# Output projection of three attentions: fp16 halves of the attended values and of the weights in place of fp32 operands

### What does this kernel compute?

```python
# attention 1 masks |i - j| > 64, attention 3 turns q and k by rotary tables
attn = jax.nn.softmax(scores, axis=-1)
out = jnp.einsum('bhqk,bhkd->bhqd', attn, V)
out = out.transpose(0, 2, 1, 3).reshape(b, s, D_MODEL)
return out @ Wo.T + bo
...
x = x + _L1_xattn_ref(_layernorm(x, axis=-1), ctx_1024, ctx_1024, ...)
```

### What does the change do?

The attended values are normalised into `att` as before, then split into an fp16 high half (VectorE) and an fp16 rest (GpSimd in attentions 2 and 3, VectorE in attention 1). Both halves are turned in fp16, copied out of PSUM in one ScalarE instruction, and multiplied with fp16 halves of 256 * `wo` in three products (high*high, high*low, low*high) for each of two contraction blocks. The halves of `wo` are made by three GpSimd instructions ahead of its loop, and TensorE waits for them (`wo_ready`) before its loop. The addition to X divides by 256. In attention 1, GpSimd's `add_bias` of batch n now comes ahead of the masking of batch n-1.

```diff
+        ident_h = t.sb("ident_h", [P, P], F16)
+        wo_scaled = t.sb("wo_scaled", [P, C, D])
+        wo_parts = t.sb("wo_parts", [P, 2, C, D], F16)
         att = t.sb("att", [P, HR, R, DH])
-        attT = t.sb("attT", [P, C, P])
+        att_parts = t.sb("att_parts", [P, 2, HR, R, DH], F16)
+        attT = t.sb("attT", [P, 2, C, P], F16)
+        ps_attT = ps_a[:, 0].bitcast(F16).rearrange("p (a c q) -> p a c q", a=2, c=C)
...
# TensorE, weigh_values
-                enough(pe, att_ready, n)
+                enough(pe, att_link, 2 * n)
# TensorE, turn_attended
-                for c in range(C):
-                    last = pe.transpose(ps_a[:, 0, c * P:(c + 1) * P], att[:, 2 * c:2 * c + 2].rearrange("p j r d -> p (j r d)"), ident[:])
+                for a in range(2):
+                    for c in range(C):
+                        last = pe.transpose(ps_attT[:, a, c], att_parts[:, a, 2 * c:2 * c + 2].rearrange("p j r d -> p (j r d)"), ident_h[:])
# TensorE, output
-                    last = pe.matmul(ps_a[:, 1], attT[:, c], wo[:, c], start=c == 0, stop=c == C - 1)
+                    for i, (x, w) in enumerate(SPLIT):
+                        last = pe.matmul(ps_a[:, 1], attT[:, x, c], wo_parts[:, w, c], start=(c, i) == (0, 0), stop=(c, i) == (C - 1, 2))
# TensorE, ahead of its loop
-            pe.wait_ge(w_in[WO], 16)
+            pe.wait_ge(wo_ready, 1)
# ScalarE
-                act.activation(attT[:], ps_a[:, 0].rearrange("p (c q) -> p c q", c=C), ACT.Copy).then_inc(attT_ready, 1)
+                act.activation(attT[:], ps_attT, ACT.Copy).then_inc(attT_ready, 1)
# VectorE, normalise
-                link = Links(dve, att_link, 1, n)
+                link = Links(dve, att_link, 2, n)
                 dve.wait_ge(sums_turned, n + 1)
                 dve.wait_ge(maxT_ready, min(n + 3, B))
                 link(dve.reciprocal(inv_sum[:], ps_sums[:, :, :, DH:DH + 1]))
+                enough(dve, att_ready, n)
+                link(dve.tensor_tensor(att[:], ps_sums[:, :, :, 0:DH], inv_sum[:].to_broadcast([P, HR, R, DH]), ALU.mult))
                 link.done()
                 enough(dve, att_turned, n)
-                dve.tensor_tensor(att[:], ps_sums[:, :, :, 0:DH], inv_sum[:].to_broadcast([P, HR, R, DH]),
-                                  ALU.mult).then_inc(att_ready, 1)
+                dve.tensor_copy(att_parts[:, 0], att[:]).then_inc(att_high, 1)
+                if windowed:
+                    dve.wait_ge(att_high, n + 1)
+                    dve.tensor_tensor(att_parts[:, 1], att[:], att_parts[:, 0], ALU.subtract).then_inc(att_ready, 1)
# VectorE, add_output
-                dve.tensor_tensor(t.X[:, n], t.X[:, n], ps_a[:, 1], ALU.add).then_inc(out_added, 1)
+                dve.scalar_tensor_tensor(t.X[:, n], ps_a[:, 1], 1.0 / W_SCALE, t.X[:, n], ALU.mult, ALU.add).then_inc(out_added, 1)
# GpSimd, after the casts of the queries and ahead of its loop
+            def output_weights():
+                pool.wait_ge(w_in[WO], 16)
+                pool.tensor_scalar(wo_scaled[:], wo[:], W_SCALE, None, ALU.mult).then_inc(wo_link, 1)
+                pool.wait_ge(wo_link, 1)
+                pool.tensor_copy(wo_parts[:, 0], wo_scaled[:]).then_inc(wo_link, 1)
+                pool.wait_ge(wo_link, 2)
+                pool.tensor_tensor(wo_parts[:, 1], wo_scaled[:], wo_parts[:, 0], ALU.subtract).then_inc(wo_ready, 1)
...
+            def attended_low(n):
+                pool.wait_ge(att_high, n + 1)
+                pool.tensor_tensor(att_parts[:, 1], att[:], att_parts[:, 0], ALU.subtract).then_inc(att_ready, 1)
...
+            output_weights()
+            for n in range(B + 2):
+                if n < B:
+                    add_bias(n)
+                if windowed and 1 <= n <= B:
+                    mask(n - 1, 0)
+                    mask(n - 1, 1)
+                if n >= 2 and not windowed:
+                    attended_low(n - 2)
```

More of the change, by code:

```diff
@@ L690, in attention @@
         pv_made, sumsT_ready, sums_turned = t.sem("pv_made"), t.sem("sumsT_ready"), t.sem("sums_turned")
-        att_link, att_ready = t.sem("att_link"), t.sem("att_ready")
+        att_link, att_high, att_ready = t.sem("att_link"), t.sem("att_high"), t.sem("att_ready")
+        wo_link, wo_ready = t.sem("wo_link"), t.sem("wo_ready")
         att_turned, attT_ready = t.sem("att_turned"), t.sem("attT_ready")
@@ L1101, in prepare_rest @@
                 dve.tensor_copy(ident_b[:], ident[:])
+                dve.tensor_copy(ident_h[:], ident[:])
                 dve.tensor_copy(slot_sel[:], slot_of_row[:].unsqueeze(2).to_broadcast([P, HR, P])).then_inc(made_consts, 1)
@@ L1243, in add_bias @@
                 if windowed:
-                    enough(pool, masked, 4 * n)
+                    enough(pool, masked, 4 * (n - 1))
                 pool.tensor_tensor(t.X[:, n], t.X[:, n], bo[:], ALU.add).then_inc(bo_added, 1)
@@ new lines, in attended_low, with mask @@
+            def attended_low(n):
+                pool.wait_ge(att_high, n + 1)
+                pool.tensor_tensor(att_parts[:, 1], att[:], att_parts[:, 0], ALU.subtract).then_inc(att_ready, 1)
+            def mask(n, pair):
+                pool.wait_ge(bo_added, min(n + 2, B))
+                pool.wait_ge(prob_ready, 2 * n + pair + 1)
+                for half in range(2):
+                    rows = slice(P // 2 * half, P // 2 * (half + 1))
+                    far = slice(P // 2 * (1 - half), P // 2 * (2 - half))
+                    heads = probT[rows, n % 2, 2 * pair:2 * pair + 2].rearrange("p r j q -> p (r j) q")[:, :, far]
+                    sign = 1 - 2 * half
+                    enough(pool, masked, 4 * n + 2 * pair + half)
+                    pool.affine_select(heads, heads, pattern=[[0, 2 * HR], [-sign, P // 2]], compare_op=ALU.is_ge, fill=0.0,
+                                       base=0, channel_multiplier=sign).then_inc(masked, 1)
```

### What does the profiler show before the change?

One profiled execution on the slowest core, in us unless ns is written; L12 is line 12 of the kernel. 1 busy time (PEld: TensorE's weight loads), 2 busy tenths in 40 slices (PEclk: granted clock), 3 DMA queues, 4 the chain that ended last, 5 costly groups with the idle time before them and its releaser, 6 DMA issues. The chain is left out here.

```text
span 1995.7 us, 40905 instructions
## 1 busy us (share of the span) xinstructions
PE 1803.9 (90%) x15928; PEld 1322.2 (66%) x15928; DVE 1473.1 (74%) x3017; ACT 1151.3 (58%) x1946; POOL 427.6 (21%) x484
## 2 busy tenths in 40 slices
PE   7959988897798999999999999997889798699997
PEld 6944456575366666666666777775667376698886
DVE  6986877666777777777777777668666777688885
ACT  3534884655355566666666666553653565387774
POOL 0000500360025422222000000001100210166564
PEclk9979999997899999999999999998999899799999
DMA  6120321002122222222100000004000402678884
GB/s 223 45 89 11 111 101 54 2 3 96 43 96 95 81 77 83 81 79 83 38 22 22 22 1 1 1 1 161 3 23 1 164 3 74 210 239 254 242 255 113
DMA packets 102399, 164.81 MB, mean 83 GB/s; under 512 B 14912, under 2 KB 75392, under 8 KB 101024
## 3 DMA queue, kind: packets, MB, share of 16 engines
q1 hardware_dynamic: 85696, 124.52, 18.4%
q0 software_dynamic: 16512, 37.68, 6.6%
HBM read 126.24 MB, written 38.03 MB: 82 GB/s over the span
## 5 line engine op out<-in xcount | busy, mean ns | idle before, releaser
L2792 PE MATMUL sl_ps_eo<-sl_w,sl_hT 128*128 128x256 f16 x3072 | 353.2, 273 | 0.8 <-DVE sl_hT L3086 0.7
L2769 PE MATMUL sl_ps_h<-sl_slot_inT,sl_w 128*128 128x512 f16 x1536 | 340.6, 380 | 6.6 <-ACT sl_h L2912 6.6
L2792 PEld LDWEIGHTS sl_ps_eo<-sl_w,sl_hT 128*128 128x128 f16 x3072 | 298.6, 98 | 35.8 <-DVE sl_hT L3086 1.3
L2912 ACT ACTIVATE sl_h<-sl_ps_h,sl_b1T 128x512 f32<-128x512 f32 x256 | 175.5, 687 | 178.2 <-PE sl_ps_h L2769 162.4
L2769 PEld LDWEIGHTS sl_ps_h<-sl_slot_inT,sl_w 128*128 128x128 f16 x1536 | 150.3, 98 | 184.4 <-ACT sl_h L2912 9.1
L3086 DVE TENSOR_TENSOR sl_hT<-sl_h,sl_hT 128x512 f16<-128x512 f32 x256 | 180.3, 706 | 94.6 <-ACT sl_hT L2915 90.2
L1152 DVE TENSOR_REDUCE at_neg_max<-at_ps 128x8 bf16<-128x1024 f32 x96 | 113.1, 1219 | 64.0 <-PE at_ps L857 64.0
L2289 PE MATMUL mo_ps_h<-mo_xgT,mo_w 128*128 128x256 f16 x1104 | 126.0, 275 | 2.6 <-issue 1.4
L2300 PE MATMUL mo_ps_eo<-mo_w,mo_hT 128*128 128x256 f16 x1104 | 124.3, 273 | 0.5 <-DVE mo_y L2541 0.5
L1027 ACT ACTIVATE at_probT<-at_ps 128x1024 f32<-128x1024 f32 x96 | 97.8, 1022 | 46.6 <-PE at_ps L887 46.6
L3100 DVE SCALAR_TENSOR_TENSOR sl_result<-sl_ps_eo,sl_b 128x256 f32<-128x256 f32 x128 | 54.3, 424 | 94.9 <-PE sl_ps_eo L2792 91.1
(11 more groups left out here) (478 smaller groups left out, 3836.5 us busy)
## 6 DMA issues: line engine op xcount, KB each, us to landing
mo_w_raw<-in_L_ffn_W SPq DMA_DIRECT2D x46, 1024.0 KB, 8.5
sl_w_in<-in_L_ffn_w SPq DMA_DIRECT2D x16, 1024.0 KB, 5.3
value_rows<-sl_xn POOLq DMA_DIRECT2D x32, 256.0 KB, 2.3
at_v<-value_rows SPq DMA_DIRECT2D x8, 1024.0 KB, 13.4
sl_xn<-keys POOLq DMA_DIRECT2D x16, 256.0 KB, 3.0
sl_xn<-values POOLq DMA_DIRECT2D x32, 128.0 KB, 2.5
mo_b<-in_L_ffn_b SPq DMA_DIRECT2D x23, 128.0 KB, 4.2
keys<-qf_w_inT SPq DMA_DIRECT2D x10, 256.0 KB, 2.1
```

Of the source, the lines that this page charges most:

```text
L2769: last = pe.matmul(ps_h[:, j % 2], w1[:, e % 2, w, k, j * P:(j + 1) * P], slot_inT[:, q % 2, x, k].rearrange("p b s -> p (b s)"), start=(k ...
L2792: last = pe.matmul(ps_eo[:, b % 2, 0:D], hT[:, hp, j, b * P:(b + 1) * P], w2[:, e % 2, w, j], start=(j, a) == (0, 0), stop=(j, a) == (HJ - ...
L2912: act.activation(h[:, j % 2], ps_h[:, j % 2], ACT.Gelu, bias=b1T[:, q // G4, j:j + 1], scale=1.0 / W_SCALE).then_inc(h_ready, 1)
```

### What were the times without the change?

| what | value |
|---|---|
| time, median of 3 runs | 1998.34 us (1996.85 to 2001.65) |
| span of the profiled execution | 1995.7 us |
| PE, DVE, ACT, POOL busy over the span | 90%, 74%, 58%, 21% |
| PE, DVE busy in 420 to 440 us (loop of attention 1) | 19.56, 14.79 us of 20 |
| PE, DVE busy in 1430 to 1450 us (loop of attention 2) | 19.33, 15.19 us of 20 |
| PE, DVE busy in 1620 to 1640 us (loop of attention 3) | 19.44, 15.52 us of 20 |
| starts of successive maxima on DVE, attention 1 | 414.86, 420.11, 425.35 us |
| the same, attention 3 | 1624.66, 1629.41, 1634.28, 1639.03 us |
| GpSimd tensor_tensor, 128x256 fp32 (L1245) | 0.73 us mean |
| fp16 matmul 128x256 in another phase (L2300), 1104 of them | 124.3 us of PE busy |
| last cast of queries on GpSimd, attention 3 | from 1591.00, takes 1.04 us |
| start of the first `turn_maxima`, attention 3 | 1591.98 us |

### Did it help?

The edit hardly moved the run time (+0.47%).

| | kernel before | changed kernel |
|---|---|---|
| median | 1993.34 us (1989.41 to 2006.19, 20 runs) | 2002.91 us (1998.44 to 2007.93, 20 runs) |
| ratio to the kernel before | 1 | 1.0047, 95% interval 1.0035 to 1.0059 |
| span of the profiled execution | 1995.7 us | 1998.7 us |

The change costs 0.47%, 9.4 us of 1993.34 by the ratio. The forecast was 2003 us, 5 us above the 1998.34 us that was known of the kernel before. Single executions of one kernel differ by more than the two profiled ones do, so their whole spans are not compared; the attentions are compared stretch by stretch, each stretch between two events of the same attention.

The account below looks back on a forecast made before the run. TensorE was fullest, 19.3 to 19.6 us of 20, but an equally long circle through VectorE also held the period. Loops -3, waits +6.8, lower clock +1.5 made +5 us, 2003 us; range 1992 to 2010.

Parts of the forecast that it names:

- a circle through VectorE: Attention loops: weighing values, maxima, normalising product, next weighing take 4.70 us a batch; nothing in it is shortened.
- the 3 us: Loop gain: 0.1 us a batch in attentions 2 and 3, 3 us; nearly nothing in attention 1.
- How much work leaves TensorE: Output and turning: 1.57 us a batch falls to about 0.9, some 0.65 us less, 31 us in all.
- The wait: Start of loops: TensorE waits for GpSimd's weight halves, 3.9 us in attention 2, 2.9 in attention 3, 6.8 in the sum.
- The low clock behind the wait: After TensorE idles at the loop starts of attentions 2 and 3, a lower granted clock adds 1.5 us.
- The ends: Ends of the loops: an added cast and subtraction but shorter matmuls come out even.
- The rival that had the batches follow TensorE's work down: VectorE's circle gives way: 42 batches lose 0.5 us each, 21 us, time 1986 us; faster by over 0.3% had 0.15.

### Why the time came out as forecast, and where the sum was off

The changed kernel took 1.0047 (1.0035 to 1.0059) times the time of the kernel before, 9.4 us more. The main cause is one wait: TensorE holds back its loops in attentions 2 and 3 until GpSimd has made the fp16 halves of the output weights, which it does only after its last cast of the queries, and so stands idle 8.1 us longer. With that wait moved to the first use of the weights, four iterations later, the changed kernel took 0.9999 (0.9983 to 1.0015) of the time before. With the three weight instructions and the wait put into the kernel before, and nothing else, that took 1.0061 (1.0037 to 1.0085).

- **TensorE's freed time buys almost nothing.** The prediction said that a circle through VectorE (weigh the values, maxima, normalise, weigh again) lasts 4.70 us in attentions 2 and 3 whatever the output costs, and gave the loops 3 us. Right: over twelve batches in each attention the loops gave 3.4 us. With half of the output product left out of the kernel before, TensorE's busy time for it fell by 20.9 us, the period stayed at 4.70 us and the kernel took 0.9979 (0.9965 to 0.9993).
- **How the 3 us are shared out was wrong.** Attention 1 was given nearly nothing and gave 1.5 us (its period went from 5.23 to 5.10 us); attentions 2 and 3 gave 0.7 and 1.2. With half of the output product left out, attention 1 gave 1.35, so its period does hang a little on TensorE's work.
- **How much work leaves TensorE was wrong by a factor of two.** The prediction had 0.65 us a batch. Output and turning went from 75.6 to 60.1 us over 48 batches, 0.32 a batch: the six fp16 products take 0.84 us and not 0.65, and the four fp16 transposes 0.41 us, where 0.24 was estimated and two fp32 ones had taken 0.45. As the circle through VectorE sets the period, this did not reach the end of the sum.
- **The wait was the right term, too small.** The prediction held the loops of attentions 2 and 3 up by 3.9 and 2.9 us, until the weight halves are made. TensorE's idle time there went from 0.92 to 5.47 and from 2.52 to 6.06 us, 4.6 and 3.5. The three instructions were estimated at 1.45 (subtract), 0.55 (cast) and 0.6 us (multiplication by 256), 2.8 with hand-overs; they took 1.15, 0.60 and 1.51, and 3.5 us from the start of the first to TensorE's release. The multiplication is the mis-sized one. The table in the Trainium skill's "GPSIMD Engine Reference", section 4.1, calls elementwise work with one input roughly line-rate on GpSimd and work with two inputs about half as fast as VectorE's; here the one-input multiplication of 512 elements took longer (1.51 us) than the two-input subtraction of 512 (1.15 us).
- **The low clock behind the wait was in the sum with 1.5 us, worked out from no row.** From batch 0's maxima to batch 3's, attentions 2 and 3 took 10.3 us longer together, 8.1 of which are the longer waits; 2.2 are left. TensorE's products ran at 0.50 to 0.53 of full clock in the first ten microseconds of attention 2's loop (the scores' products took 2.05 us there, 1.10 before). The price of the clock shows where no wait stands: from batch 1's maxima to batch 2's took 3.06 us at 1.00 in the kernel before and 4.07 at 0.50 in the changed one, and from batch 2's to batch 3's took 4.40 us at 1.00 and 5.76 at 0.70, both in the kernel before. Attention 2 had that dip before the change already, so its growth holds only a part of what the low clock costs it. That the clock costs all of the 2.2 us is argued from these stretches and not shown by a run: with idle products put into the wait, 1.89 us of it left idle, the clock fell all the same. The Trainium skill's "TensorE: Matmul & The Clock Gate", under "What's actually happening", says that the gate knows just two states, 1.2 and 2.4 GHz. The profile's windows agree, 0.50 and 1.00 with mixtures only where a change falls inside.
- **The ends did not come out even, as the prediction had them.** From the last maxima to the first product of the next phase the changed kernel takes 1.3 us more in attention 2 (22.5 to 23.7 us) and 1.1 in attention 3 (22.5 to 23.5). The granted clock goes with most of it. TensorE stands idle for 1.74 us ahead of the last batch's weighing, where it was 1.32, and the clock over the last 15 us is 0.89 in both attentions, where it was 1.00: in attention 3 that weighing took 1.77 us instead of 1.08 and the turning of its sums 1.11 instead of 0.66. In the execution with the filled wait, whose instructions here are the same, the weighing took 1.08 us and the end of attention 3 22.8 us. How the rest is shared between the clock and the added cast, subtraction and wider copy stays open.

So the sum, with measured terms: -3.4 + 8.1 + 2.2 + 2.3 = +9.2 us, where +5 was forecast and +9.4 measured. The stretches come from single executions, so this agreement is no closer than they are. That the measured 2002.91 us lies next to the forecast 2003 is luck: the runs of the kernel before that were known first had a median of 1998.34 us, 5 us above the 1993.34 us of the twenty, and that made up for the 4.4 us missing from the sum. Of the outcomes, "slower by over 0.3%" came true, which had 0.40, and "within 0.3%" had 0.45.

The rival that had the batches follow TensorE's work down, to 1986 us, fell with the run that left out half of the output product: it gave 4 us where that rival wants about 20.

### What carries over to other kernels?

An engine at 97% may still have a second circle of the same length beside it. Follow one batch from a wait back to the same wait; if what is to be shortened is not in that chain, the gain becomes idle time, however full the engine looks. Preparing operands once is cheap in sum and dear in place: put the wait for them at their first use, not ahead of the loop, and check what the preparing engine does last before it starts.

### What did the runs show of the hardware?

GpSimd's multiplication of 128x512 fp32 by a constant took 1.49 to 1.53 us in all three attentions, 2.9 to 3.0 ns an element of a partition, while its cast of as many elements to fp16 took 0.60 us and its subtraction of two inputs to fp16 1.15 us. VectorE's normalising product on 128x256 took 0.42 us.

The granted clock at the ends of the loops goes with how much TensorE has to do there. Over the last 15 us of attentions 2 and 3 it was 1.00 in all four stretches of the kernels with the whole fp32 output product (the kernel before, without and with the wait added). It was 0.66 to 0.90 in all eight stretches of the others: the changed kernel, that with the wait moved, that with the wait filled, and the kernel before with half of the output product left out. Each is a single execution. The lower clock goes with less work for TensorE in them; no run shows whether that is its cause.

The granted clock also fell in the router of the last phase, which the change does not touch. The 24 small products there took 2.74 us in the profiled execution of the kernel before:

```profile
1690.85 2.74 PE L2242 MATMUL mo_ps_eo<-mo_wr,mo_xT 128*128 128x8 f32 x24
```

In the changed kernel:

```profile
1692.00 5.13 PE L2276 MATMUL mo_ps_eo<-mo_wr,mo_xT 128*128 128x8 f32 x24
```

In the kernel before with the wait added:

```profile
1696.42 5.13 PE L2251 MATMUL mo_ps_eo<-mo_wr,mo_xT 128*128 128x8 f32 x24
```

They took 5.13 us as well in the kernel with the wait moved, whose time equals that of the kernel before, and with half of the output product left out, and 3.20 us with the filled wait. The kernel before kept its clock through these products. So the 2.4 us here do not go with the change's cost and are no part of the sum; that the fp16 output lowers the clock at this place is not borne out, since the version with the whole fp32 output had it too.
